# A linear recurrence with clipped state: the TensorE and SyncE programs written out without loops, no memset of the state between passes, first x rows requested earlier and laid over every third partition

## The chip, the cores and the metric

The kernel runs on one core of one Trainium2 chip. The metric is device time in microseconds (us) of one execution; less is better. "The time before" is the median of three runs. The profile is of one further execution of the same program.

## The reference, cut to what matters

Two layers run in sequence over x (64 batches, 128 positions, 512 channels). The change lies in the recurrence of the first. After a projection, a causal convolution and a layer norm, xn (64, 128, 1024) drives a scan over the 128 positions with a state of 16 x 1024 per batch, starting at zero:

```python
def step(h, inputs):
    ad, bd, xt, ct = inputs
    h = jnp.clip(h * ad[:, :, None] + bd[:, :, None] * xt[:, None, :], -10.0, 10.0)
    yt = jnp.einsum('bd,bdh->bh', ct, h)
    return (h, yt)
_, ys = jax.lax.scan(step, h0, (Ad..., Bd..., xn..., Cm...))
y = ys.transpose(1, 0, 2) + D * xn
return y * jax.nn.silu(gate) @ W_out.T
```

`gate` is the other half of the input projection. The second layer is an attention block; it is not touched.

## The kernel before, in words

The program is a chain of stages with a barrier of all engines between them: coefficients, the front (projection, convolution, norm), a preparation of the scan's small factors, the scan, a merge (output projection), and attention. The change is in the stage of the function `scan`.

A state tile has 128 partitions = 8 batches x 16 state channels, and 1024 columns. `GP = 2` such groups (g = 0, 1) run side by side, so that the 64 batches take `NPASS = 4` passes. A pass has 128 positions in `NTB = 16` blocks of `TB = 8` positions; n counts the 64 blocks. Names of the scan carry the prefix `sc_` in the rows.

For each position t and group g, TensorE computes the outer product bd x xt (`drive`: two matmuls into `bx_ps[g]`, a contraction over 48 rows, once for each half `dh` of the 1024 columns). VectorE then runs one custom instruction on 128x1024 that scales the old state, adds `bx_ps[g]` and clips (`state`); 1024 of them in all. TensorE reads the state back with the C factors four matmuls at a time (`read`, into `y_ps`). Each `bx_ps[g]` has one buffer, so `drive` of the next position waits for VectorE's step of the same group (`clipped`). Between the two drives of a position TensorE also does three matmuls of the gate projection (`gate_part`, twelve for each of its tiles), which needs `x_high` and `x_low`, a split of the float32 input `x_raw`. So TensorE's fixed order for one position is: drive g 0, three gate matmuls, drive g 1, read of the position before.

The 48 contraction rows hold three bf16 parts of B against three bf16 parts of x (`PAIRS`). For each block SyncE fetches `b_rows` (8 DMAs: `SPANS`, 16, 16, 8 and 8 rows for each dh, each source row broadcast), `x_rows` (6 DMAs of 256 KB: three windows of 16 rows for each dh), the small factors `kc`, the skip input `dx` (4 DMAs), and, each fourth block, a new `x_raw` of 1 MB. `x_rows` and `b_rows` are double-buffered by the parity `par` of n; SyncE asks for block n when TensorE has done the drives of block n - 2. GpSimd multiplies the fetched B rows by a mask that keeps the batch of each row (L749), spreads the C factors (`c_cols`, L755), adds `dx` to the finished y (L741) and splits `x_raw` (L731, L734). ScalarE copies y out of PSUM (L871), applies SiLU to the gate (L892) and issues the stores.

TensorE, GpSimd, ScalarE and SyncE hold eight blocks (`UNROLL = 8`) in a loop. TensorE and GpSimd have the first eight blocks written out ahead of their loop (`Fori(1, BODIES)`, seven turns); ScalarE and SyncE have a loop over passes with a loop of two turns in it. VectorE's program is written out in full. At the start of each pass VectorE waits until TensorE has read the last state of the pass before (`y_done`), then clears `state[:, 1]` with a memset (L853).

## Time and profile before

| | |
|---|---|
| time, median of 3 runs | 3939.57 us (3935.53 to 3942.89) |
| the profiled execution, its own time | 3941.66 us |
| its span in the trace | 3940.0 us |
| mean granted TensorE clock | 0.964 |
| scan: first VectorE step starts, last ends | 822.46 us, 2183.64 us |
| VectorE steps of the scan | 1024 |

The span runs from the first to the last instruction in the trace; 1.66 us of the execution's own time lie around it. Times within the profile are counted from the span's start. TensorE has two rows: PE (matmuls) and PEld (weight loads); SPq, ACTq and PEq are the queues that issue DMAs or branches on SyncE, ScalarE and TensorE.

### The profile page before, as it was taken

The page shows a single profiled execution, that of the slowest core. Times are in us where ns is not written, and L with a number is a line of the kernel's source. Part 1 is how long each engine was busy: PE and PEld are TensorE (multiplying, and loading weights), DVE is VectorE, ACT ScalarE, POOL GpSimd, SP SyncE. Part 2 cuts the span into 40 slices and gives each one's busy share as a digit, 9 for nine tenths or more (in the row PEclk, how much of TensorE's full clock was granted, in tenths as well). Part 3 has the DMA queues.
Part 4 walks back from the last instruction along what each step waited for, and adds up shares of the span by engine and source line. Part 5 has one row for each costly group of instructions (what it writes and reads, how often), then busy time and mean ns, then how long its engine had stood idle before and what let it go on. Part 6 is the DMA issues. An engine that isn't in the chain of part 4 may idle for free. (4 is left out here: it accounts for less than half of the span.)

```text
span 3940.0 us, 67683 instructions
## 1 busy us (share of the span) xinstructions
PE 3668.5 (93%) x22080; PEld 2199.3 (56%) x22120; DVE 2970.8 (75%) x3486; ACT 1396.2 (35%) x3618; POOL 1545.9 (39%) x1324
## 2 busy tenths in 40 slices
PE   8999998469999999999999799979999999999997
PEld 4555555423323332332333578867777777777776
DVE  5999999779989998998999655545665565656564
ACT  3666666301111111111111111114555555555554
POOL 2888888444445444445444400002122212221221
PEclk9999998579999999999999899989999999999999
DMA  3344433589988898987988666653323332223221
GB/s 130 145 152 158 150 148 139 160 150 188 196 171 179 183 186 165 198 172 171 186 174 179 252 237 238 243 196 87 97 94 88 94 97 93 88 90 100 91 77 54
DMA packets 296096, 590.64 MB, mean 150 GB/s; under 512 B 62048, under 2 KB 111824, under 8 KB 277968
## 3 DMA queue, kind: packets, MB, share of 16 engines
q1 hardware_dynamic: 243152, 487.29, 47.3%
q10 hardware_dynamic: 47616, 83.91, 7.6%
q0 software_dynamic: 5120, 16.78, 1.1%
q8 instruction: 116, 1.90, 0.2%
q14 instruction: 92, 0.75, 0.1%
HBM read 400.12 MB, written 187.70 MB: 149 GB/s over the span
## 5 line engine op out<-in xcount | busy, mean ns | idle before, releaser
L860 DVE CUSTOM_DVE_ANT_0 sc_state<-sc_state,sc_bx_ps,sc_kc 128x1024 f32<-128x1024 f32 x1024 | 1297.6, 1338 | 50.0 <-PE sc_bx_ps L786 47.4
L812 PE MATMUL sc_y_ps<-sc_state,sc_c_cols 128*32 128x512 f32 x4088 | 552.4, 613 | 0.0
L786 PEld LDWEIGHTS sc_bx_ps<-sc_x_rows,sc_b_rows 48*128 48x128 bf16 x2048 | 98.3, 93 | 702.0 <-DVE sc_state L860 441.5
L786 PE MATMUL sc_bx_ps<-sc_x_rows,sc_b_rows 48*128 48x512 bf16 x2048 | 404.7, 392 | 77.9 <-DMA sc_x_rows<-xparts 37.1
L258 PE MATMUL fr_xr_ps<-fr_xT,win 128*128 128x512 f32 x1024 | 463.7, 596 | 3.1 <-DVE fr_conv L297 1.0
L1490 ACT ACTIVATE at_probs<-at_scores,at_less 128x128 f32<-128x128 f32 x1024 | 362.2, 402 | 83.2 <-DVE at_less L1601 83.2
L892 ACT ACTIVATE sc_gate<-sc_gate_ps 128x512 f32<-128x512 f32 x128 | 76.5, 598 | 865.6 <-issue 624.6
L297 DVE SCALAR_TENSOR_TENSOR fr_conv<-fr_xr_ps,conv_w,fr_conv 128x508 f32<-128x508 f32 (+2 forms) x384 | 284.6, 741 | 75.3 <-ACT fr_conv L354 66.2
L258 PEld LDWEIGHTS fr_xr_ps<-fr_xT,win 128*128 128x128 f32 x1024 | 195.9, 191 | 211.8 <-issue 208.3
L1234 POOL TENSOR_TENSOR scales<-scales,at_x 128x512 f32<-128x512 f32 x64 | 81.3, 1270 | 501.3 <-DVE scales L1621 501.3
L749 POOL TENSOR_TENSOR sc_b_rows<-sc_b_rows,sc_mask 112x1024 bf16<-112x1024 bf16 x128 | 271.1, 2140 | 15.5 <-DMA sc_b_rows<-bparts 15.3
L755 POOL TENSOR_TENSOR sc_c_cols<-head_mask,sc_kc 128x128 f32<-128x128 f32 x256 | 94.5, 401 | 454.8 <-DMA sc_kc<-chunks 445.9
L741 POOL TENSOR_TENSOR sc_y<-sc_y_raw,sc_dx 128x512 f32<-128x512 f32 x128 | 164.2, 1283 | 247.0 <-ACT sc_y_raw L871 247.0
L1225 POOL TENSOR_TENSOR at_norm<-at_var,powers 128x1 f32<-128x1 f32 x64 | 41.5, 649 | 552.7 <-DVE at_var L1573 552.4
L1490 ACT ACTIVATION_READ_ACCUMULATOR at_probs<-at_scores,at_less 128x1 f32 x1024 | 248.1, 242 | 0.0
L1013 PE MATMUL me_sums<-me_w_high,me_z_high 128*128 128x512 f32 x512 | 213.5, 417 | 12.0 <-DVE me_z_low L1046 8.9
L1015 PE MATMUL me_sums<-me_w_low,me_z_high 128*128 128x512 f32 x512 | 202.7, 396 | 0.0
L1014 PE MATMUL me_sums<-me_w_high,me_z_low 128*128 128x512 f32 x512 | 202.4, 395 | 0.0
L1241 POOL TENSOR_TENSOR at_result<-at_result,scales 128x512 f32<-128x512 f32 x64 | 87.8, 1372 | 291.1 <-DVE at_result L1626 291.1
L1076 ACT ACTIVATE me_z_high<-me_z 128x512 fp32r<-128x512 f32 x128 | 81.1, 634 | 335.3 <-DVE me_z L1042 335.3
L798 PE MATMUL sc_gate_ps<-sc_x_high,w_high 128*128 128x512 f32 x512 | 193.9, 461 | 0.0
L420 POOL TENSOR_TENSOR fr_xn<-fr_xn,fr_rows 128x1024 f32<-128x1024 f32 x64 | 151.5, 2367 | 89.1 <-ACT fr_xn L374 89.1
(257 smaller groups left out, 7192.7 us busy)
## 6 DMA issues: line engine op xcount, KB each, us to landing
sc_x_rows<-xparts SPq DMA_DIRECT2D x384, 256.0 KB, 8.9
xparts<-fr_parts SPq DMA_DIRECT2D x384, 128.0 KB, 1.7
dx<-fr_dx SPq DMA_DIRECT2D x64, 512.0 KB, 2.6
sc_dx<-dx SPq DMA_DIRECT2D x256, 128.0 KB, 11.2
gate<-sc_gate ACTq DMA_DIRECT2D x128, 256.0 KB, 9.6
y<-sc_y ACTq DMA_DIRECT2D x256, 128.0 KB, 6.1
me_y<-y SPq DMA_DIRECT2D x32, 1024.0 KB, 9.2
me_gate<-gate SPq DMA_DIRECT2D x64, 512.0 KB, 7.0
```

Source lines behind the costliest of these rows:

```text
L258: mm = pe.matmul(xr_ps[c % 3][:].rearrange("p b t -> p (b t)"), win[:, i, c * P:(c + 1) * P], xT[:, par, i], start=False, stop=i == KC - 1)
L297: op = nc.vector.scalar_tensor_tensor(out=conv[:, c % 2, :, i:], in0=xr_ps[c % 3][:, :, 0:S - i], scalar=k["conv_w"][:, c, 3 - i:4 - i], i ...
L741: nc.gpsimd.tensor_tensor(y[:, u], y_raw[:, u], dx[:, par, u], ALU.add).then_inc(y_added, 1)
L749: op = nc.gpsimd.tensor_tensor(b_rows[:, par, g], b_rows[:, par, g], over(mask[:].unsqueeze(1), [ROWS, TB, P]), ALU.mult)
L786: mm = pe.matmul(bx_ps[g][:, dh * 512:(dh + 1) * 512], b_rows[rows, par, g, t], x_rows[rows, par, g, t * 512:(t + 1) * 512], start=True, s ...
L798: mm = pe.matmul(gate_ps[c % 2][:], w[:, part % KC, c * P:(c + 1) * P], x[:, half, part % KC], start=part == 0, stop=part == 11)
L812: mm = pe.matmul(y_ps[t // 4][rows, :], c_cols[:, at_par, g, t], state[:, t % 2, g, dh * 512:(dh + 1) * 512], start=t % 4 == 0, stop=t % 4 ...
L860: op = nc.vector._custom_dve(bass.dve_ops.TENSOR_ADD_SAT, out=state[:, t % 2, g], in0=state[:, 1 - t % 2, g], in1=bx_ps[g][:], s0=kc[:, pa ...
L1013: pe.matmul(sums[b][:], z_high[:, c % 4, cols], w_high[:, c], start=c == 0, stop=False)
L1014: pe.matmul(sums[b][:], z_low[:, c % 4, cols], w_high[:, c], start=False, stop=False)
L1015: mm = pe.matmul(sums[b][:], z_high[:, c % 4, cols], w_low[:, c], start=False, stop=c == DC - 1)
L1490: op = nc.scalar.activation(probs[:, b % 2, j, i * S:(i + 1) * S], scores[:, j, i], ACT.Exp, bias=less[:, i, j:j + 1], accum_out=total[:, ...
```

## The change

TensorE's and SyncE's programs of the scan are written out for all 64 blocks; every number in them is then a constant. GpSimd's and ScalarE's loops stay. VectorE's memset of the state and its wait for `y_done` at each pass go; the first step of a pass reads a one-column tile of zeros, broadcast, in place of the old state. The three windows of x rows and the B rows are interleaved: row r of window w lies on partition `64 * dh + 3 * r + w` and no longer on `64 * dh + 16 * w + r` (the mask on the host follows). For block 0 SyncE asks for the x rows ahead of its wait for `cleared` (VectorE's memset of part of `b_rows`), then for the B rows, then for `x_raw`. `x_high` of the first `x_raw` is made by ScalarE, and GpSimd masks the first B rows ahead of `x_low`; TensorE waits for `x_high` at the first gate matmul and for `x_low` only at the ninth of twelve.

```diff
-SPANS = [(0, 16, 0), (16, 16, 1), (32, 8, 2), (40, 8, 0)]
+SPANS = [(0, 0, 16, 0), (1, 0, 16, 1), (2, 0, 8, 2), (2, 8, 8, 0)]
...
+        zero = m.sb("zero", [P, 1])
...
         @block.sync
-            sp.wait_ge(cleared, 1)
-            sp.dma_start(x_raw[:], d["xT"][0]).then_inc(raw_loaded, 16)
...
+                        for w, first, count, pb in SPANS:
+                            rows = slice(64 * dh + NW * first + w, 64 * dh + NW * (first + count), NW)
...
-                        rows = slice(64 * dh + 16 * w, 64 * dh + 16 * w + 16)
-                        sp.dma_start(x_rows[rows, par], src[GB * slot:GB * slot + 16]).then_inc(x_loaded[par], 16)
+                            rows = slice(64 * dh + w, 64 * dh + KR, NW)
+                            sp.dma_start(x_rows[rows, par], src[GB * slot:GB * slot + 16]).then_inc(x_loaded[par], 16)
+
+                if n == 0:
+                    x_in()
+                    sp.wait_ge(cleared, 1)
+                    b_in()
+                    sp.dma_start(x_raw[:], d["xT"][0]).then_inc(raw_loaded, 16)
+                else:
+                    sp.wait_ge(driven, 2 * TB * n - 2 * TB + DRIVE_BIAS)
+                    b_in()
+                    x_in()
...
-            passes(sp, step)
+            for n in range(NPASS * NTB):
+                step(n)
...
         @block.gpsimd
+                if first and i == 0:
+                    split(0, 0)
                 pool.wait_ge(kc_loaded[par], 8 * same_parity(n, i) + 16)
...
-            split(0, 0)
...
         @block.tensor
-                            pe.wait_ge(raw_split, q + 2)
+                            pe.wait_ge(raw_copied, q + 1)
                         pe.wait_ge(gate_done, DC * q + c + 1)
+                    if part == 2 * KC and c == 0:
+                        pe.wait_ge(raw_split, q + 2)
...
-            for i in range(UNROLL):
-                step(i, i, i // 4, True)
-            with pe.Fori(1, BODIES) as body:
-                for i in range(UNROLL):
-                    step(i, UNROLL * body + i, 2 * body + i // 4, False)
+            for n in range(NPASS * NTB):
+                step(n % UNROLL, n, n // 4, n < UNROLL)
...
         @block.vector
-                if n % NTB == 0:
-                    dv.wait_ge(y_done, TB * n + Y_BIAS)
-                    nc.vector.memset(state[:, 1], 0.0).then_inc(zeroed, 1)
-                    dv.wait_ge(zeroed, n // NTB + 1)
...
-                        op = nc.vector._custom_dve(..., in0=state[:, 1 - t % 2, g], in1=bx_ps[g][:],
+                        op = nc.vector._custom_dve(..., in0=over(zero[:], [P, DI]) if n % NTB == 0 and t == 0 else state[:, 1 - t % 2, g], in1=bx_ps[g][:],
...
         @block.scalar
+            act.wait_ge(raw_loaded, 16)
+            nc.scalar.activation(x_high[:, 0], x_raw[:], ACT.Copy).then_inc(raw_copied, 1)
             passes(act, step)
```

Three places in the order of the instructions. The first is the end of TensorE's loop body before: the last position of a block, then the branch back (a MATMUL row is one instruction unless it carries a count; brackets name the semaphores it waits for).

```order
L786 MATMUL sc_bx_ps<-sc_x_rows,sc_b_rows 128x512 [waits sc_clipped]
L786 MATMUL sc_bx_ps<-sc_x_rows,sc_b_rows 128x512
L798 MATMUL sc_gate_ps<-sc_x_low,w_high 128x512 x3
L783 REGISTER_ALU
L786 MATMUL sc_bx_ps<-sc_x_rows,sc_b_rows 128x512 [waits sc_clipped]
L786 MATMUL sc_bx_ps<-sc_x_rows,sc_b_rows 128x512
L812 MATMUL sc_y_ps<-sc_state,sc_c_cols 32x512 [waits sc_clipped]
L812 MATMUL sc_y_ps<-sc_state,sc_c_cols 32x512 x3
L828 REGISTER_ALU
L828 COMPARE_AND_BRANCH
```

In the changed program the same point of the sixteenth block is followed by the next block's first drive, which waits on constants:

```order
L803 MATMUL sc_bx_ps<-sc_x_rows,sc_b_rows 128x512 [waits sc_clipped]
L803 MATMUL sc_bx_ps<-sc_x_rows,sc_b_rows 128x512
L831 MATMUL sc_y_ps<-sc_state,sc_c_cols 32x512 [waits sc_clipped]
L831 MATMUL sc_y_ps<-sc_state,sc_c_cols 32x512 x3
L803 MATMUL sc_bx_ps<-sc_x_rows,sc_b_rows 128x512 [waits sc_clipped,sc_b_masked,sc_x_loaded0]
L803 MATMUL sc_bx_ps<-sc_x_rows,sc_b_rows 128x512
L817 MATMUL sc_gate_ps<-sc_x_high,w_high 128x512 [waits sc_gate_done,sc_raw_copied]
L817 MATMUL sc_gate_ps<-sc_x_high,w_high 128x512 x2
```

The register instructions and the branch are gone, and nothing stands between the last `read` and the next `drive`.

The second place is SyncE at the start of the scan, before (the rows up to the loop's entry) and after. The DMAs of the first block follow in the order B, x, kc before.

```order
L690 UNCONDITIONAL_BRANCH [waits barrier_Pool_Activation_PE_DVE_SP_release]
L693 DMA sc_x_raw<-in_xT 128x2048 [waits sc_cleared]
L681 UNCONDITIONAL_BRANCH
L682 UNCONDITIONAL_BRANCH
L682 ISA
L702 ISA [waits sc_driven]
```

```order
L691 UNCONDITIONAL_BRANCH [waits barrier_Pool_Activation_PE_DVE_SP_release]
L713 DMA sc_x_rows<-xparts 16x2x4096 x6
L705 DMA sc_b_rows<-bparts 16x2x1024 [waits sc_cleared]
L705 DMA sc_b_rows<-bparts 16x2x1024
L705 DMA sc_b_rows<-bparts 8x2x1024 x2
L705 DMA sc_b_rows<-bparts 16x2x1024 x2
L705 DMA sc_b_rows<-bparts 8x2x1024 x2
L719 DMA sc_x_raw<-in_xT 128x2048
L725 DMA sc_kc<-chunks 128x48 [waits sc_y_done]
L728 DMA sc_x_raw<-in_xT 128x2048 [waits sc_raw_split]
```

The x rows have moved from behind `x_raw` and the B rows to the front, ahead of the wait for `cleared`; `x_raw` has moved behind the B rows.

The third place is GpSimd at the start of the scan, before and after.

```order
L731 TENSOR_TENSOR sc_x_high<-sc_x_raw,powers 128x2048 [waits sc_raw_loaded,sc_cleared,sc_mask_ready]
L734 TENSOR_TENSOR sc_x_low<-sc_x_raw,sc_x_high 128x2048 [waits sc_raw_copied]
L749 TENSOR_TENSOR sc_b_rows<-sc_b_rows,sc_mask 112x1024 [waits sc_b_loaded0]
L749 TENSOR_TENSOR sc_b_rows<-sc_b_rows,sc_mask 112x1024
L755 TENSOR_TENSOR sc_c_cols<-head_mask,sc_kc 128x128 [waits sc_y_done,sc_kc_loaded0]
L755 TENSOR_TENSOR sc_c_cols<-head_mask,sc_kc 128x128 x3
```

```order
L765 TENSOR_TENSOR sc_b_rows<-sc_b_rows,sc_mask 112x1024 [waits sc_b_loaded0,sc_cleared,sc_mask_ready]
L765 TENSOR_TENSOR sc_b_rows<-sc_b_rows,sc_mask 112x1024
L750 TENSOR_TENSOR sc_x_low<-sc_x_raw,sc_x_high 128x2048 [waits sc_raw_copied]
L773 TENSOR_TENSOR sc_c_cols<-head_mask,sc_kc 128x128 [waits sc_y_done,sc_kc_loaded0]
L773 TENSOR_TENSOR sc_c_cols<-head_mask,sc_kc 128x128 x3
```

The mask of the first B rows has moved from third to first; the making of `x_high` has gone to ScalarE; `x_low` now stands behind the mask and ahead of `c_cols`.

## Rows read from the trace of the kernel before

**Rows 1.** The page: busy time of each engine, share of the span, instructions.

```profile
PE 3668.5 (93%) x22080; PEld 2199.3 (56%) x22120; DVE 2970.8 (75%) x3486; ACT 1396.2 (35%) x3618; POOL 1545.9 (39%) x1324
```

**Rows 2.** Timeline of VectorE over the scan: start, duration, instruction, count, idle before.

```profile
822.46 1.34 DVE L860 CUSTOM_DVE_ANT_0 sc_state<-sc_state,sc_bx_ps,sc_kc 128x1024 f32<-128x1024 f32 x1 [20.16 <-PE sc_bx_ps L786]
...
829.26 2.59 DVE L860 CUSTOM_DVE_ANT_0 sc_state<-sc_state,sc_bx_ps,sc_kc 128x1024 f32<-128x1024 f32 x2 [0.96 <-PE sc_bx_ps L786]
832.17 12.61 DVE L860 CUSTOM_DVE_ANT_0 sc_state<-sc_state,sc_bx_ps,sc_kc 128x1024 f32<-128x1024 f32 x10 [0.32 <-issue]
845.12 303.78 DVE L860 CUSTOM_DVE_ANT_0 sc_state<-sc_state,sc_bx_ps,sc_kc 128x1024 f32<-128x1024 f32 x240 [0.34 <-PE sc_bx_ps L786]
1159.22 1.76 DVE L853 MEMSET sc_state<- 128x2048 f32 x1 [10.32 <-PE sc_y_ps L812]
...
1328.87 1.34 DVE L860 CUSTOM_DVE_ANT_0 sc_state<-sc_state,sc_bx_ps,sc_kc 128x1024 f32<-128x1024 f32 x1 [4.49 <-PE sc_bx_ps L786]
...
2122.86 60.78 DVE L860 CUSTOM_DVE_ANT_0 sc_state<-sc_state,sc_bx_ps,sc_kc 128x1024 f32<-128x1024 f32 x48 [1.00 <-DMA sc_kc<-chunks]
```

**Rows 3.** Timeline of TensorE's matmuls around the second branch back.

```profile
1328.09 0.61 PE L786 MATMUL sc_bx_ps<-sc_x_rows,sc_b_rows 48*128 48x512 bf16 x2 [4.24 <-issue]
...
1338.26 0.39 PE L786 MATMUL sc_bx_ps<-sc_x_rows,sc_b_rows 48*128 48x512 bf16 x2
1338.58 0.96 PE L798 MATMUL sc_gate_ps<-sc_x_low,w_high 128*128 128x512 f32 x3
1339.47 0.39 PE L786 MATMUL sc_bx_ps<-sc_x_rows,sc_b_rows 48*128 48x512 bf16 x2
1339.79 1.06 PE L812 MATMUL sc_y_ps<-sc_state,sc_c_cols 128*32 128x512 f32 x8
1340.79 0.39 PE L786 MATMUL sc_bx_ps<-sc_x_rows,sc_b_rows 48*128 48x512 bf16 x2
```

**Rows 4.** Waits over the whole span: idle us in total, times, longest.

```profile
PE sc_bx_ps L786 <- issue: 29.6, 6, 5.7
```

**Rows 5.** Timeline of ScalarE after the branch back at the fourth pass.

```profile
1848.83 1.46 ACTq L877 DMA_DIRECT2D y<-sc_y  x2
1859.29 1.28 ACT L892 ACT_TABLE_LOAD   x1 [12.04 <-PE sc_gate_ps L798]
```

**Rows 6.** Timeline of GpSimd after its second branch back.

```profile
1310.21 1.28 POOL L741 TENSOR_TENSOR sc_y<-sc_y_raw,sc_dx 128x512 f32<-128x512 f32 x1 [3.82 <-ACT sc_y_raw L871]
1311.45 4.23 POOL L749 TENSOR_TENSOR sc_b_rows<-sc_b_rows,sc_mask 112x1024 bf16<-112x1024 bf16 x2
```

**Rows 7.** SyncE's own waits: what for, us in total, times, longest.

```profile
SPq L693 <- DVE sc_b_rows L842: 2.3, 1, 2.3
```

**Rows 8.** Timeline of all engines at the scan's start.

```profile
799.69 0.35 SPq L693 DMA_DIRECT2D sc_x_raw<-in_xT  x1
...
800.75 3.40 SPq L702 DMA_DIRECT2D sc_b_rows<-bparts  x8
804.43 3.15 SPq L708 DMA_DIRECT2D sc_x_rows<-xparts  x6
...
809.10 4.50 POOL L734 TENSOR_TENSOR sc_x_low<-sc_x_raw,sc_x_high 128x2048 fp32r<-128x2048 f32 x1
813.55 4.19 POOL L749 TENSOR_TENSOR sc_b_rows<-sc_b_rows,sc_mask 112x1024 bf16<-112x1024 bf16 x2
...
821.65 0.61 PE L786 MATMUL sc_bx_ps<-sc_x_rows,sc_b_rows 48*128 48x512 bf16 x2 [35.60 <-DMA sc_x_rows<-xparts]
821.85 1.48 POOL L755 TENSOR_TENSOR sc_c_cols<-head_mask,sc_kc 128x128 f32<-128x128 f32 x4 [4.11 <-DMA sc_kc<-chunks]
```

**Rows 9.** Busy time and DMA by stretch; last two numbers are DMA share, GB/s.

```profile
806.00:821.00 15.00, 0.00 (x0) 0.00 (x0) 0.00 (x0) 0.00 (x0) 11.66 (x4) 0.50 1.05 128
...
1354.00:1366.00 12.00, 12.00 (x73) 3.84 (x72) 12.00 (x11) 1.45 (x3) 7.16 (x4) 1.00 1.00 136
```

**Rows 10.** Groups by line, of ScalarE in the front stage.

```profile
L384 ACT ACTIVATE fr_squares<-fr_xn 128x1024 f32<-128x1024 f32 x64 | 66.9, 1046 | 0.0
```

More of the change, by code:

```diff
@@ new lines, in _, with step, b_in, x_in @@
+            NW = len(WINDOWS)
+            def step(n):
+                p, at, par, q = n // NTB, n % NTB * TB, n % 2, n // 4
+                batches, positions = slice(GP * GB * p, GP * GB * (p + 1)), slice(at, at + TB)
+                groups = slice(GP * p, GP * (p + 1))
+                def b_in():
+                    for dh in range(2):
+                        for w, first, count, pb in SPANS:
+                            rows = slice(64 * dh + NW * first + w, 64 * dh + NW * (first + count), NW)
+                            src = d["bparts"][pb:pb + 1, groups, positions]
+                            sp.dma_start(b_rows[rows, par].rearrange("b g t c -> b g (t c)"),
+                                         over(src.rearrange("o g t c -> o g (t c)"), [count, GP, TB * P])).then_inc(b_loaded[par], 16)
+                def x_in():
+                    for dh in range(2):
+                        src = d["xparts"][dh, 3 * GB * GP * p:3 * GB * GP * (p + 1), positions].rearrange("(g r) t c -> r g (t c)", g=GP)
+                        for w, slot in enumerate(WINDOWS):
+                            rows = slice(64 * dh + w, 64 * dh + KR, NW)
[9 more added lines that the diff above has]
+                    x_in()
@@ L727, in split @@
             def split(q, half):
-                pool.wait_ge(raw_loaded, 16 * q + 16)
-                reached(pool, gate_made, DC * q - DC + GATE_BIAS)
-                nc.gpsimd.tensor_tensor(x_high[:, half].rearrange("p c n -> p (c n)"), x_raw[:].rearrange("p c n -> p (c n)"),
-                                        over(k["powers"][:, 3:4], [P, KC * 4 * S]), ALU.mult).then_inc(raw_copied, 1)
+                if not (isinstance(q, int) and q == 0):
+                    pool.wait_ge(raw_loaded, 16 * q + 16)
+                    reached(pool, gate_made, DC * q - DC + GATE_BIAS)
+                    nc.gpsimd.tensor_tensor(x_high[:, half].rearrange("p c n -> p (c n)"), x_raw[:].rearrange("p c n -> p (c n)"),
+                                            over(k["powers"][:, 3:4], [P, KC * 4 * S]), ALU.mult).then_inc(raw_copied, 1)
                 pool.wait_ge(raw_copied, q + 1)
@@ L859, in _ @@
                         dv.wait_ge(driven, 2 * TB * n + 2 * t + g + 1 + DRIVE_BIAS)
-                        op = nc.vector._custom_dve(bass.dve_ops.TENSOR_ADD_SAT, out=state[:, t % 2, g], in0=state[:, 1 - t % 2, g], in1=bx_ps[g][:],
+                        op = nc.vector._custom_dve(bass.dve_ops.TENSOR_ADD_SAT, out=state[:, t % 2, g], in0=over(zero[:], [P, DI]) if n % NTB == 0 and t == 0 else state[:, 1 - t % 2, g], in1=bx_ps[g][:],
                                                    s0=kc[:, par, 0, g, t:t + 1], s1=kc[:, par, 1, g, t:t + 1])
@@ L1754 @@
         for half in range(2):
-            pick_mask[64 * half + b:64 * half + KR:GB, b] = 1.0
+            for window in range(len(WINDOWS)):
+                for row in (b, b + GB):
+                    pick_mask[64 * half + len(WINDOWS) * row + window, b] = 1.0
         for t in range(4):
```

23 lines of the change are left out of this document (6 added, 17 removed).

## The prediction

> **What bounds the kernel now.** I read the page first, then the timeline of VectorE over the scan, then TensorE's timeline at the gaps. The page puts PE at 93% of the span and VectorE at 75% [rows 1], an average over stages that says little about the scan. The scan's own timeline shows a long stretch without a gap: 240 VectorE steps from 845.12 in 303.78 us [rows 2]. A step lasts 1.34 us but the next begins before its end, so the pace is (303.78 - 1.34) / 239 = 1.265 us, or 20.25 us for a block of 16 steps. VectorE can go a little faster: ten steps in 12.61 us make 1.252 [rows 2]. TensorE explains the rest. One position of it, from drive to drive, is 1338.26 to 1340.79 = 2.53 us, with starts 0.32, 0.89, 0.32 and 1.00 us apart for drive, gate, drive and read, and no idle time in it [rows 3]. Half of 2.53 is 1.265. So in the steady scan TensorE's fixed order sets the pace, with VectorE just behind it, and anything that halts TensorE moves the end by its whole length: VectorE can make up only 0.013 us a step.
>
> Such halts are what the change is about. TensorE's drives waited six times for nothing that the profile shows, 29.6 us in all and 5.7 at most [rows 4]. Six is the number of times that its loop of seven turns branches back. One of them ends at 1328.09, after 4.24 us, directly behind the branch [rows 3]. None lies in the 240 steps from 845.12, which hold the rest of the written-out blocks, the entry into the loop and its first turn (blocks 1 to 15): straight code of either kind runs without a halt, and only the branch back costs.
>
> **The sum of the repeated stalls.** From 845.12 to the last step's end (2122.86 + 60.78 = 2183.64) are 1338.5 us for 1008 steps [rows 2]. At the undisturbed pace they need 1007 x 1.2654 + 1.34 = 1275.6 us. The difference, 62.9 us, is all that stalls cost after the first block. One wait in it is for kc, 1.00 us [rows 2]; I leave it in. The other 61.9 us belong to the six branches, and come in two kinds. In the middle of a pass VectorE idles 4.49 us [rows 2] and loses a further 2 to 3 us, since TensorE restarts with drives of 0.61 us in place of 0.39 [rows 3]. At the start of a pass the same branch is followed by the chain that VectorE's memset makes: last read, y_done, memset of 1.76 us, first step, `clipped`, next drive; VectorE idles 10.32 us ahead of the first of these memsets [rows 2].
>
> The changed TensorE program has no branch between blocks, and the first step of a pass waits only for what every step waits for. Both kinds go: **-62 us**. The reading of a broadcast zero in 8 of 1024 steps I take as free: same instruction, same 128x1024 output. If it were as slow as the memset is long (1.76 against 1.34), it would be 8 x 0.42 = 3 us; if it read faster, TensorE's 2.53 us would still set the pace.
>
> What hides behind the TensorE halt today and comes next? ScalarE's and GpSimd's loops still branch back. After a branch at a pass ScalarE issues its last store at 1848.83 and starts the gate's SiLU at 1859.29, released by TensorE's matmuls [rows 5]: its branch lies within these 10 us. TensorE needs that tile's bank again only when the next block begins, 20.25 us after this one began, and the tile was made in its fourth position, 10 us after: about 10 us to spare. GpSimd branches ahead of block 24's work, within 3.82 us that it idles for ScalarE's copy, and has masked block 24's B rows by 1311.45 + 4.23 = 1315.7 [rows 6]; TensorE would need them, without its halt, near 1328.87 - 4.49 = 1324.4 [rows 2]: 8.7 us to spare. Both covers hold, and I cost them at 0. SyncE's DMAs of all blocks now have constant addresses and no register work; it was waiting for TensorE before, so that gives nothing.
>
> **The start of the scan.** Before: SyncE waits 2.3 us for `cleared` [rows 7] and asks for `x_raw` at 799.69, for B at 800.75, for x from 804.43 to 807.58; the first drive runs at 821.65, having waited for the x rows [rows 8], and VectorE starts at 822.46 [rows 2]. In between, from 806 to 821 us, the DMA engines count as fully busy and move 128 GB/s [rows 9]. That is six transfers of 256 KB, each into 16 neighbouring partitions: 1.57 MB / 128 = 12.3 us of it. In the steady scan x moves at 136 GB/s beside full engines too [rows 9].
>
> After: SyncE starts at 799.69 - 2.3 = 797.4. The six x requests end at 800.6 and the eight of B at 804.0 (3.15 and 3.40 us [rows 8]). How fast x now lands no row shows. Bounds: the present 128 GB/s (12.3 us), and the issue time of 3.15 us. I take twice the present rate, 6.1 us, because 16 rows over 46 partitions share whatever is narrow in 16 neighbours with fewer others. Then x has landed at about 804.5, B at 806.5 (2 us behind it, bounded by the 3.4 us of its issue), and `x_raw` and kc at 809.5. GpSimd masks B (4.19 us [rows 8]) until 810.8; first drive 811, first VectorE step 811.8. ScalarE's copy of `x_raw` I size from a 128x1024 ACTIVATE of 1.05 us [rows 10], twice it: 2.1 us, until 811.6, so the first gate matmul hardly waits. GpSimd then makes `x_low` (4.50) until 816.1 and `c_cols` (1.48) until 817.6 [rows 8]. TensorE's first read needs `c_cols`, and everything behind it waits: it stands in order ahead of the drives of position 2. The clock is at 1.2 GHz there (granted 0.50 [rows 9]), so I size this read at 1.9 us, not quite twice the 1.00 of [rows 3]; those drives come at 819.5 and the fifth VectorE step at about 820.3; it was at 829.26 [rows 2]. **-9 us**. The first drive gains 10.6, and 1.6 of it is lost to `x_low` standing ahead of `c_cols`.
>
> The Trainium skill ("SBUF — State Buffer", on the DMA port swizzle) says that a transfer is bound by the SBUF ports its partitions reach, 27.2 GB/s each, four for 16 neighbours. The row's 128 GB/s lies above the 109 that this gives, so the rule holds only roughly here; by it the new rows reach eight ports, 218 GB/s, and x would take 7.2 us, which makes the start gain 8 us and not 9.
>
> Block 1 is next in line. SyncE goes on only when `x_low` is made (816.1): `x_raw` 0.4, dx 2.9, B 3.4, x 3.2 us of issue [rows 8], so kc is asked for near 827 and lands behind x near 831; block 1 begins near 836. It fits, with 5 us to spare.
>
> Sum: 62 + 9 = 71. The profiled execution took 3941.7 us; 71 less is 3870.7, and the median of the runs lies 2.1 below it, so 3868.6, which I give as 3869.
>
> **The rivals.**
> (a) The x rows land no faster than now; the source side, rows far apart in memory, could be the narrow part. Then x lands at 810.5, B at 812.5, the mask ends at 816.7, `x_raw` has landed and is copied by 817.3, `x_low` at 821.8, `c_cols` at 823.3, fifth step at 826. The start gains 3 us and not 9: 3875. No row decides between the two; what favours my case is that `x_raw`, with pieces of like size into 128 partitions, landed ahead of this stretch in a few us [rows 8].
> (b) A branch of ScalarE or GpSimd comes through. The six halts of TensorE average 29.6 / 6 = 4.9 us [rows 4]; if another engine's took their place at half to full size, 15 to 29 us come back: 3884 to 3898. The covers of 9 to 10 us above speak against it.
> (c) Slower: the written-out TensorE program has to be fetched as it runs, and each block could halt for code as a branch does now. One halt of 4.24 us [rows 3] in each of the 48 blocks that came out of later turns would cost 204 us: about 4072. It decides from 71 / 4.24 = 17 halts on. Against it: blocks 1 to 15 had none. The Trainium skill ("Runtime: NRT & Kernel Launch", Instruction fetch mechanics) has it that straight code is prefetched in sequence and only a taken branch outside a small window waits for its target; by that rule too (c) should not come.
> (d) More than this: kc's wait goes, the restart at the low clock is shorter, the first read is not late, or VectorE's 1.252 us becomes the pace (13 us over 1008 steps): 3855 to 3861.
>
> **How the numbers follow.** My forecast 0.60, with its own range 3861 to 3876 (start gain between 2 and 11 us, the zero operand's 3 us, and a few us of other stages). Rival (a) 0.15, (b) 0.13, (c) 0.04, (d) 0.05, and 0.03 for no change, where the loop entry I took as proof is a special case. The range 3859 to 3886 holds my case, (a), part of (b) and (d), about 0.84. A measurement of this kernel tells some 0.2% from no change, 8 us; faster by more than that has 0.93, within it 0.03, slower 0.04.
>
> **What the profile of the changed kernel would show.** No TensorE drive waiting on "issue" in the scan; VectorE without gaps over a few tenths of a us after the first block, about 1276 us from its 17th step to the last; no VectorE memset of 1.76 us at passes; a DMA rate of about 250 GB/s while x lands (128 would mean (a)); GpSimd's order mask, `x_low`, `c_cols` at the start with TensorE's first read just behind. The prediction is wrong if VectorE's pace in straight stretches is no longer 1.265, if gaps of 2 us or more remain each eighth block, or if another stage moves by more than 3 us.

## The result and the profile after

The changed kernel took **3880.62 us** (median of 4 runs, 3878.33 to 3881.31), beside 3938.70 for the kernel before on the same chip (4 runs, 3935.53 to 3942.89): ratio 0.9848, 95% interval 0.9832 to 0.9863. That is 58.1 us less; 71 were forecast (3869 us, with a range of 3859 to 3886). The profiled execution took 3878.33 us with a span of 3876.7, and 3941.66 before; those two stand 63.3 us apart, because the one of before lies 3.0 above its median and the one of after 2.3 below. The kernel before took between 3934 and 3943 us on the chips used here, so each experiment's time stands beside that of before on its own chip.

The page's busy times hardly changed. Beside [rows 1] they say little about the scan:

```profile
PE 3647.6 (94%) x22120; PEld 2192.4 (57%) x22120; DVE 2963.8 (76%) x3483; ACT 1396.2 (36%) x3619; POOL 1541.6 (40%) x1323
```

Timeline of VectorE in the changed kernel, from the scan's first memset (L858) on; to be read beside [rows 2]:

```profile
796.12 1.76 DVE L858 MEMSET sc_b_rows<- 32x2048 uint32 x1 [0.77 <-PEq L457]
...
817.19 1.34 DVE L874 CUSTOM_DVE_ANT_0 sc_state<-sc_zero,sc_bx_ps,sc_kc 128x1024 f32<-128x1024 f32 x1 [18.81 <-PE sc_bx_ps L803]
...
823.80 2.59 DVE L874 CUSTOM_DVE_ANT_0 sc_state<-sc_state,sc_bx_ps,sc_kc 128x1024 f32<-128x1024 f32 x2 [0.80 <-PE sc_bx_ps L803]
826.71 12.61 DVE L874 CUSTOM_DVE_ANT_0 sc_state<-sc_state,sc_bx_ps,sc_kc 128x1024 f32<-128x1024 f32 x10 [0.32 <-issue]
844.24 1.34 DVE L874 CUSTOM_DVE_ANT_0 sc_state<-sc_state,sc_bx_ps,sc_kc 128x1024 f32<-128x1024 f32 x1 [4.92 <-PE sc_bx_ps L803]
846.23 1.34 DVE L874 CUSTOM_DVE_ANT_0 sc_state<-sc_state,sc_bx_ps,sc_kc 128x1024 f32<-128x1024 f32 x1 [0.64 <-PE sc_bx_ps L803]
...
1149.64 2.59 DVE L874 CUSTOM_DVE_ANT_0 sc_state<-sc_zero,sc_bx_ps,sc_kc 128x1024 f32<-128x1024 f32 x2
...
1157.56 316.10 DVE L874 CUSTOM_DVE_ANT_0 sc_state<-sc_state,sc_bx_ps,sc_kc 128x1024 f32<-128x1024 f32 x250 [0.29 <-issue]
...
1805.52 316.10 DVE L874 CUSTOM_DVE_ANT_0 sc_state<-sc_state,sc_bx_ps,sc_kc 128x1024 f32<-128x1024 f32 x250 [0.29 <-issue]
```

Two things are to be seen. The pass begins at 1149.64 with two steps that read the zero tile, with no idle time ahead of them and none behind; where there had been 10.32 us before a memset there is nothing, and 250 steps run in one piece across the places where TensorE's loop had branched. And there is a gap that was not there: 4.92 us ahead of 844.24, the 17th step, the first of block 1 (blocks count from 0).

TensorE's waits in the scan, over the whole span (idle us in total, times, longest), and its row at the new gap:

```profile
PE sc_bx_ps L803 <- POOL sc_b_rows L765: 32.1, 1, 32.1
PE sc_bx_ps L803 <- DMA sc_x_rows<-xparts: 4.9, 1, 4.9
PE sc_y_ps L831 <- POOL sc_c_cols L773: 1.1, 1, 1.1
```

```profile
843.46 0.61 PE L803 MATMUL sc_bx_ps<-sc_x_rows,sc_b_rows 48*128 48x512 bf16 x2 [4.93 <-DMA sc_x_rows<-xparts]
```

The first of these is the first drive. Before, it waited last for the x rows [rows 8]; now it waits for GpSimd's mask of the B rows. The row of [rows 4], 29.6 us on "issue", has no successor.

What follows a halt costs time too. In the 5 us behind the branch that ends at 1328.09 before, the granted clock was 0.50 (1.2 GHz), after 4 to 5 us in which TensorE stood still, and a pair of drive matmuls took 0.61 us in place of 0.39 [rows 3]. Behind the new gap of the changed kernel the same shows. The two stretches, before and after (the number ahead of the last two is the granted clock):

```profile
1328.00:1333.00 5.00, 4.91 (x17) 1.35 (x17) 2.68 (x2) 0.17 (x1) 0.00 (x0) 0.50 1.02 163
```

```profile
843.40:848.00 4.60, 4.54 (x17) 1.34 (x17) 2.68 (x2) 0.00 (x0) 4.30 (x6) 0.53 1.11 218
```

This is what is called the restart below. SyncE and GpSimd at the scan's start, beside [rows 8], and the DMA rate, beside [rows 9]:

```profile
795.63 3.93 SPq L713 DMA_DIRECT2D sc_x_rows<-xparts  x6
799.60 5.40 SPq L705 DMA_DIRECT2D sc_b_rows<-bparts  x8
805.04 0.43 SPq L719 DMA_DIRECT2D sc_x_raw<-in_xT  x1
805.52 0.47 SPq L725 DMA_DIRECT2D sc_kc<-chunks  x1
820.81 0.33 SPq L728 DMA_DIRECT2D sc_x_raw<-in_xT  x1
821.19 2.52 SPq L733 DMA_DIRECT2D sc_dx<-dx  x4
823.75 5.43 SPq L705 DMA_DIRECT2D sc_b_rows<-bparts  x8
829.22 3.82 SPq L713 DMA_DIRECT2D sc_x_rows<-xparts  x6
```

```profile
812.09 4.20 POOL L765 TENSOR_TENSOR sc_b_rows<-sc_b_rows,sc_mask 112x1024 bf16<-112x1024 bf16 x2 [63.89 <-DMA sc_b_rows<-bparts]
816.24 4.54 POOL L750 TENSOR_TENSOR sc_x_low<-sc_x_raw,sc_x_high 128x2048 fp32r<-128x2048 f32 x1
820.74 1.48 POOL L773 TENSOR_TENSOR sc_c_cols<-head_mask,sc_kc 128x128 f32<-128x128 f32 x4
```

```profile
798.00:807.00 9.00, 0.00 (x0) 0.00 (x0) 0.38 (x14) 0.00 (x0) 0.00 (x0) 0.50 1.07 149
```

Between 805.99 and 820.81 SyncE asks for nothing: it stands at the wait for `raw_split`, which GpSimd gives when `x_low` is made (816.24 + 4.54). Everything for block 1 is behind it, and meanwhile the DMA engines run dry (the last two numbers, share and GB/s):

```profile
815.00:818.00 3.00, 1.61 (x5) 0.96 (x5) 0.81 (x1) 1.07 (x1) 3.00 (x2) 0.50 0.00 0
818.00:821.00 3.00, 3.00 (x11) 1.11 (x9) 2.38 (x3) 0.00 (x0) 3.00 (x2) 0.60 0.00 0
```

Time from request to landing (the last number, us) of the first and of the last x request of block 0, asked for at 795.63 and 798.97:

```profile
sc_x_rows<-xparts SPq DMA_DIRECT2D x1, 256.0 KB, 5.0
```

```profile
sc_x_rows<-xparts SPq DMA_DIRECT2D x1, 256.0 KB, 10.5
```

The front stage sets the scan's start anew in each execution, so all kernels are compared from the stage's first VectorE memset, that of `b_rows` (797.90 before, 796.12 after). All columns are worked out from VectorE timelines, in us:

| kernel | first step | 17th step | 17th step to the end of the last | time | beside before |
|---|---|---|---|---|---|
| before | 24.56 | 47.22 | 1338.5 | 3938.70 | |
| after | 21.07 | 48.12 | 1277.4 | 3880.62 | 3938.70 |
| e1_te_flat | 24.88 | 47.03 | 1296.2 | 3899.35 | 3938.21 |
| e2_zero_only | 25.32 | 47.55 | 1318.5 | 3920.49 | 3938.21 |
| e3_flat_zero | 24.89 | 48.07 | 1275.8 | 3879.56 | 3938.21 |
| e4_raw_later | 20.92 | 43.43 | 1275.5 | 3874.06 | 3938.21 |
| e5_dense | 21.68 | 48.92 | 1278.3 | 3880.15 | 3937.68 |
| e6_padded | 20.96 | 47.85 | 1277.6 | 3880.35 | 3937.68 |
| e7_cols_first | 20.76 | 41.67 | 1275.5 | 3872.02 | 3937.68 |
| e8_dense_all | 21.49 | 43.79 | 1277.1 | 3875.36 | 3937.68 |
| e9_b_first | 21.76 | 46.55 | 1275.5 | 3873.37 | 3934.22 |
| e10_b_between | 18.67 | 40.63 | 1275.5 | 3869.23 | 3934.22 |
| e11_near_source | 20.88 | 43.26 | 1275.5 | 3871.81 | 3942.79 |
| e12_wide_rows | 16.05 | 37.53 | 1275.7 | 3868.30 | 3942.79 |

The times of e11 and e12, and of before beside them, are single runs; all others are medians of 4 to 9.

### The profile page after: what moved, and what is told of

It is laid out like the page before. It is cut to its first block and busy times, and to the rows that moved or that the text cites. A ratio compares the mean times of both kernels' runs of the same rounds, so it can differ in the third digit from the quotient of the medians.

```text
span 3876.7 us, 64241 instructions
## 1 busy us (share of the span) xinstructions
PE 3647.6 (94%) x22120; PEld 2192.4 (57%) x22120; DVE 2963.8 (76%) x3483; ACT 1396.2 (36%) x3619; POOL 1541.6 (40%) x1323
```

## The experiments

**One half of the repeated stalls at a time.** The loop of TensorE written out, all else as before:

```diff
-            with pe.Fori(1, BODIES) as body:
-                for i in range(UNROLL):
-                    step(i, UNROLL * body + i, 2 * body + i // 4, False)
+            for n in range(NPASS * NTB):
+                step(n % UNROLL, n, n // 4, n < UNROLL)
```

> The kernel before with one edit: TensorE's program of the scan without its loop. The memset of the state at each pass stays, SyncE's loops and rows and order stay. My theory (the branch back costs TensorE about 4.9 us each time, and at a pass the memset's chain comes on top of it): the three stalls in the middle of a pass, 6.8 to 7.7 us each, go to nothing, and the three at a pass keep only the chain last read, memset, first step, about 6 us each. Gain about 62 - 18 = 44 us, so about 3895 us; TensorE's six waits for issue (29.6 us) are gone. Rival (branch and memset hide each other at a pass): the stalls at a pass stay at 12 to 13 us, gain about 22 us, 3917 us.

Ratio 0.9904 (0.9889 to 0.9919), 38.9 us less by the medians, and 42.3 from the 17th step to the last in the traces; 44 were expected. TensorE's waits on "issue" are gone. VectorE at block 13 and at the second pass:

```profile
1088.71 2.60 DVE L857 CUSTOM_DVE_ANT_0 sc_state<-sc_state,sc_bx_ps,sc_kc 128x1024 f32<-128x1024 f32 x2 [1.27 <-PE sc_bx_ps L786]
...
1152.02 1.76 DVE L850 MEMSET sc_state<- 128x2048 f32 x1 [2.52 <-PE sc_y_ps L812]
...
1157.99 1.34 DVE L857 CUSTOM_DVE_ANT_0 sc_state<-sc_state,sc_bx_ps,sc_kc 128x1024 f32<-128x1024 f32 x1 [0.32 <-PE sc_bx_ps L786]
1160.50 108.90 DVE L857 CUSTOM_DVE_ANT_0 sc_state<-sc_state,sc_bx_ps,sc_kc 128x1024 f32<-128x1024 f32 x86 [1.17 <-PE sc_bx_ps L786]
1269.69 60.45 DVE L857 CUSTOM_DVE_ANT_0 sc_state<-sc_state,sc_bx_ps,sc_kc 128x1024 f32<-128x1024 f32 x48 [0.29 <-issue]
```

The stalls in mid-pass are gone. At the pass the memset's chain alone costs 2.52 + 1.76 us and then a restart (0.32, 1.17). Beside e3 below, which has neither branch nor memset, e1 needs 1296.2 - 1275.8 = 20.4 us more; 1.27 of them are the gap at block 13, which leaves 6.4 for each of three passes. The other half, the memset replaced by the zero tile and the loops kept:

```diff
-                if n % NTB == 0:
-                    dv.wait_ge(y_done, TB * n + Y_BIAS)
-                    nc.vector.memset(state[:, 1], 0.0).then_inc(zeroed, 1)
-                    dv.wait_ge(zeroed, n // NTB + 1)
...
+                        ... in0=over(zero[:], [P, DI]) if n % NTB == 0 and t == 0 else state[:, 1 - t % 2, g] ...
```

> The kernel before with the other edit alone: no memset and no wait for the last read at a pass, the first step reads the broadcast zero; all loops stay. My theory: the three stalls at a pass shrink from about 13 us to those in the middle of a pass (7 to 7.7 us), gain 16 to 18 us, so about 3921 us, and the gap ahead of the first step of a pass is about 5 to 6 us, as long as TensorE's branch. Rival (the memset hides behind the branch): gain under 3 us, 3936 us or more.

Ratio 0.9955 (0.9939 to 0.9970), 17.7 us less (20.0 in the traces, from the 17th step on), as expected. TensorE's six waits are still there, and the first step of a pass now shows the branch alone, at the size of the one in mid-pass:

```profile
PE sc_bx_ps L787 <- issue: 29.4, 6, 5.1
```

```profile
1152.99 1.34 DVE L860 CUSTOM_DVE_ANT_0 sc_state<-sc_zero,sc_bx_ps,sc_kc 128x1024 f32<-128x1024 f32 x1 [4.95 <-PE sc_bx_ps L787]
...
1323.14 1.34 DVE L860 CUSTOM_DVE_ANT_0 sc_state<-sc_state,sc_bx_ps,sc_kc 128x1024 f32<-128x1024 f32 x1 [5.40 <-PE sc_bx_ps L787]
```

**Both, with the old rows and the old start.** Both edits above and SyncE written out; 16 neighbouring partitions per copy, and `x_raw`, B, x as before.

> The kernel before with TensorE's and SyncE's programs without loops and without the memset, but with the old rows (windows of 16 neighbours) and the old order at the start of the scan. My theory: all six stalls go and the start is as before: 62 us less, 3877 us, the 17th VectorE step 47.2 us after VectorE's first memset of the scan, as before, with no gap at block 1. So this would be 3 to 4 us faster than the full change, whose new start order and rows then cost more than they bring. SyncE's issues of the B rows tell what slows them in the full change (0.67 us each against 0.32): 0.32 here means the row step of three, 0.67 means constant addresses. Rival (the gap of 5 us at block 1 comes from the written-out SyncE program): it shows here too, and the time is 3881 to 3885 us.

Ratio 0.9848 (0.9834 to 0.9861), the same as the whole change. So the other part of the change, the new start and the new rows, brought nothing here, and it cost less than was expected too: e3 was to be 3 to 4 us faster than the whole change and is 1.1 faster by the medians, 1.6 in the scan of the traces, which the noise covers. Block 1 starts with a gap of 0.86 us and not of 5, so the written-out SyncE program is not what makes the gap of the changed kernel. From the 17th step on, e3 needs 1275.8 us, the undisturbed pace that was worked out beforehand (1275.6). SyncE's requests, with constants as in the changed kernel but dense rows:

```profile
799.28 3.11 SPq L704 DMA_DIRECT2D sc_b_rows<-bparts  x8
802.43 2.65 SPq L710 DMA_DIRECT2D sc_x_rows<-xparts  x6
```

Beside 5.40 and 3.93 after the change, it is the partition step of three, and not the written-out program, that lengthens the issue; e5, which differs from the changed kernel in the rows alone, shows 3.11 and 2.69.

**The second raw x request moved behind block 1's loads.** To the changed kernel:

```diff
-                if n % 4 == 0:
-                    sp.wait_ge(raw_split, q + 2)
-                    sp.dma_start(x_raw[:], d["xT"][q + 1]).then_inc(raw_loaded, 16)
+                def raw_in():
+                    sp.wait_ge(raw_split, q + 2)
+                    sp.dma_start(x_raw[:], d["xT"][q + 1]).then_inc(raw_loaded, 16)
+                if n % 4 == 0 and n > 0:
+                    raw_in()
                 sp.wait_ge(y_added, 2 * n + 1)
...
+                if n == 1:
+                    raw_in()
```

> The full change with one request moved: SyncE asks for the second x_raw, which waits until GpSimd has split the first, after block 1's loads and no longer ahead of them. My theory (SyncE stood at that wait until 820.8 us and so asked for block 1's x rows from 829 us on, which then were late): block 1's rows are asked for by about 818 us, the wait of TensorE for x rows (4.9 us) and the slow restart behind it go, 6 to 7 us less than the full change, about 3874 us. Rival (the x rows' transfer or the 5.4 us issue of B is what makes them late, whatever the order): under 2 us, 3879 us.

Ratio 0.9837 (0.9823 to 0.9850), 3874.06 us. SyncE asks for block 1 at 810.72 and 816.13 instead of 823.75 and 829.22, and VectorE runs through the 17th step:

```profile
810.72 5.37 SPq L705 DMA_DIRECT2D sc_b_rows<-bparts  x8
816.13 3.80 SPq L713 DMA_DIRECT2D sc_x_rows<-xparts  x6
```

```profile
826.26 2.59 DVE L878 CUSTOM_DVE_ANT_0 sc_state<-sc_state,sc_bx_ps,sc_kc 128x1024 f32<-128x1024 f32 x2 [1.28 <-PE sc_bx_ps L807]
829.16 21.38 DVE L878 CUSTOM_DVE_ANT_0 sc_state<-sc_state,sc_bx_ps,sc_kc 128x1024 f32<-128x1024 f32 x17 [0.31 <-issue]
```

The edit moves two things at once, SyncE's wait and the 1 MB of the raw x, which stood ahead of block 1's rows. The 1 MB is not the cause: in the changed kernel it has landed 5.1 us behind its request of 820.81, near 825.9, before the first x row of block 1 is asked for at 829.22, while the wait left the DMA engines idle from 815 to 821.

```profile
sc_x_raw<-in_xT SPq DMA_DIRECT2D x1, 1024.0 KB, 5.1
```

So the gap at block 1 was SyncE's wait in order, and it cost 48.12 - 43.43 = 4.7 us to the 17th step and 1.9 of restart behind it.

**The changed kernel with dense rows** (dense: the 16 partitions of a copy are neighbours). `rows = slice(64 * dh + 16 * w, 64 * dh + 16 * w + 16)` for x, B and mask likewise, the new order kept.

> The changed kernel with one part undone: each copy's 16 partitions of x and B are neighbours again, as before the change; the order of SyncE's requests at the start stays the new one. What is in dispute: what the spreading is worth, and whether it or the order of the requests is behind the long issue times. Theory A (the row step of three costs issue time and hardly helps the transfer): B's eight requests are issued in about 3.2 us instead of 5.4, x's in about 2.6 instead of 3.9, the x rows arrive at about 130 GB/s instead of 149, the second raw x request still stands before block 1's x rows, the wait of TensorE at block 1 shrinks from 4.9 us by the 3.5 us of issue, and the time is 3877 to 3880. Rival B (spreading is what brings block 0 in early): the first VectorE step comes 1.5 us or more later after the stage's first memset than the 21.07 us of the changed kernel, and the time is 3881 to 3884.

3880.15 us, ratio 0.9852 (0.9837 to 0.9868): neither theory. The issue is short as A said, but x comes in at 132 GB/s, the mask starts at 16.58 us behind the stage's memset instead of 15.97, and the first step comes 0.6 us later than with spread rows (B wanted 1.5). VectorE's idle time at block 1 is 3.33 us instead of 4.92, less of a cut than A's 3.5. The two effects of the spreading, a slower issue and a faster transfer, nearly cancel as long as the SyncE wait is there (0.5 us by the medians; the scan of the trace is 1.8 us longer with dense rows).

**Padding the source.** The copy of x with 516 positions a row instead of 512.

> The changed kernel with the copy of x in memory padded: each of its rows is 516 positions long instead of 512, four never written or read, so that the 16 sources of one request no longer lie a power of two apart. In dispute: why the spread rows come at 149 GB/s and not at twice the 128 of the dense ones. Rival (the source's pitch is the limit): the x rows of the start come at 200 GB/s or more, the mask on GpSimd starts 2 us or more earlier, and the time falls by 2 us or more, to 3878 or less. Theory (something else than the source's pitch is the limit): the rate stays at 145 to 155 GB/s and the time at 3880 to 3881.

3880.35 us (0.9854, 0.9839 to 0.9870), and 159 GB/s between 798 and 807; the next kernel, without the padding, shows 159 as well. The rival wanted 200 GB/s or more, so the power of two in the source is not the limit. The 149 and the 159 of kernels with the same x requests show how far one such window varies; it begins 1.9 us behind the stage's memset in one and 1.1 in the other.

**C columns ahead of `x_low`.** To e4, GpSimd's `split(0, 0)` moved behind the making of `c_cols`.

> The kernel of the run before that moved the second raw x request, and in block 0 GpSimd makes the C columns ahead of the low part of x instead of behind it. There, TensorE waited 1.30 us at the first read for the columns, which stood behind the 4.55 us of the low part. Theory: the columns take 1.1 us and come before TensorE asks, the low part ends 1.1 us later than now, at which TensorE's first product with it is not reached or waits under 1 us, so the start is 0.3 to 1.3 us shorter and the time 3873, against 3874.06. Rival: the wait moves whole to the low part, and the time is 3874.

3872.02 us (0.9833, 0.9820 to 0.9847), 17th step at 41.67 instead of 43.43. Neither the read nor the product with `x_low` waits now:

```profile
819.64 1.34 DVE L878 CUSTOM_DVE_ANT_0 sc_state<-sc_zero,sc_bx_ps,sc_kc 128x1024 f32<-128x1024 f32 x1 [0.63 <-PE sc_bx_ps L807]
820.89 30.29 DVE L878 CUSTOM_DVE_ANT_0 sc_state<-sc_state,sc_bx_ps,sc_kc 128x1024 f32<-128x1024 f32 x24
```

**The same with dense rows.**

> The kernel of the run above (second raw x request behind block 1's loads, C columns first) with the 16 partitions of each copy neighbours again. Theory A (the row step only costs issue time): B's rows are asked for 1.3 us earlier and issued in 3.2 us instead of 5.4, the mask starts 1 to 3 us earlier, and the time is 3871 to 3873. Rival B (the transfer of x, slower when dense, is what block 0 waits for): the mask starts no earlier, or later, and the time is 3873 to 3876.

3875.36 us (0.9840, 0.9827 to 0.9854), 3.3 us above e7, on the same chip, though the two ranges overlap a little (3872.36 to 3877.38, and 3871.09 to 3872.91). In the trace the mask starts later (16.38 instead of 15.66), the 17th step comes 2.1 us later, and a gap of 1.7 us stands ahead of block 5, where TensorE waits for x rows. Theory A fell: once SyncE no longer stands at the wait, the slower transfer of dense rows counts and their shorter issue doesn't.

```profile
922.13 0.39 PE L807 MATMUL sc_bx_ps<-sc_x_rows,sc_b_rows 48*128 48x512 bf16 x2 [1.51 <-DMA sc_x_rows<-xparts]
```

Window 798 to 807 of e8 and of e7:

```profile
798.00:807.00 9.00, 0.00 (x0) 0.00 (x0) 0.77 (x15) 0.00 (x0) 0.00 (x0) 0.50 1.04 132
```

```profile
798.00:807.00 9.00, 0.00 (x0) 0.00 (x0) 1.14 (x15) 0.00 (x0) 0.00 (x0) 0.50 1.04 159
```

**B ahead of x.** To e7, block 0's requests in the order B, x, raw x.

> The kernel with the C columns first (3872.02 us), with the first requests in another order: B's rows (the half that the clearing doesn't touch ahead of the wait for it), then x's, then the raw x. There, asked for in the order x, B, raw x, GpSimd's mask starts at 812.57, 15.66 us behind the stage's first memset, TensorE starts at 816.86, and the raw x is in at 815.22. In dispute: whether asking for x first, as the change does, is the right order. Theory (B must come first, since 4.2 us of mask follow it and nothing follows x): B's eight requests are out about 5.5 us after the stage's memset, the mask starts 9 to 11 us behind it and is over at 13 to 15; x needs about 10 us from its first request at 5.5 and lands at 15 to 17, so the first VectorE step comes 17 to 19 us behind the memset instead of 20.76; ScalarE's copy behind the raw x may then hold the gate product back to the present time, so the time is 3869 to 3872. Rival (the requests share their engines, so x that is asked for later lands as much later): the first VectorE step is at 20.5 or later, and the time is 3872 to 3875.

3873.37 us (0.9842, 0.9829 to 0.9856): the rival. GpSimd masks at 6.87 us behind the stage's memset, earlier than thought, but x is in only at 18.9 and the raw x at 21.4, and the gate product waits 3.89 us for ScalarE's copy of it. With all of B ahead of all of x the first step comes 1.0 us later than in e7 and the 17th 4.9 later.

**Half of x, B, raw x, half of x.**

```diff
-                    x_in()
+                    x_in((0,))
+                    b_in((1,))
                     sp.wait_ge(cleared, 1)
-                    b_in()
+                    b_in((0,))
                     sp.dma_start(x_raw[:], d["xT"][0]).then_inc(raw_loaded, 16)
+                    x_in((1,))
```

> As the run before, in the order first half of x, B, raw x, second half of x. Theory: the half of x uses the time until the clearing is done, the mask starts 10 to 12 us behind the stage's memset, the raw x lands about 14 us behind it and its copy is over at 16, ahead of the second half of x at 16 to 17; the first VectorE step comes at 17 to 18.5 instead of 20.76 and nothing waits behind it, so the time is 3869 to 3871. Rival (block 1's requests on SyncE stand behind the same fourteen and the raw x, so what is won ahead of block 0 is lost at block 1): the steps of block 0 start earlier but a wait of TensorE for rows of block 1 shows at the 17th, and the time is 3872.

3869.23 us (3867.94 to 3872.81). Its kernel before, on that chip, took 3934.22, so the ratio is 0.9833 (0.9820 to 0.9847), that of e7. The mask starts at 9.60 and the raw x is in at 12.55, both a little earlier than the theory had it; the first step comes at 18.67, 0.2 beyond its bound, and the 17th 1.04 us ahead of e7's, with no wait at block 1. By the trace it is the better one; by time the two can't be told apart. Both are ahead of the changed kernel in the traces, where the scan takes 1317.2 us (e7) and 1316.1 (e10) from the stage's memset to the last step's end, against 1325.5. Of the times, the intervals of the ratios overlap (e7's 0.9820 to 0.9847, the change's 0.9832 to 0.9863), but the slowest run of e7, 3872.91, lies below the fastest of the change, 3878.33, while before differed by 1 us between their chips.

**What limits the x rows.** Two kernels differ from e7 in block 0's source or destination. Both put other data into block 0 than the reference has, so they tell of time alone, and each ran once. First the source: 16 pieces of 8192 bytes that follow one another.

```diff
-                    x_in()
+                    for dh in range(2):
+                        for w in range(3):
+                            rows = slice(64 * dh + w, 64 * dh + KR, NW)
+                            src = d["xparts"][dh, 2 * w:2 * w + 2].rearrange("g (r t) c -> r g (t c)", t=TB)
+                            sp.dma_start(x_rows[rows, par], src).then_inc(x_loaded[par], 16)
```

> To find why x rows come at about 150 GB/s in packets of 8192 bytes that take 0.95 us each, where packets of the same size of the raw x take 0.3 to 0.5 us. The kernel with the C columns first, in which block 0 (its first six requests alone) takes its x rows from other places of the copy: 16 pieces of 8192 bytes that follow one another, instead of pieces from 16 rows of the copy; the destinations and sizes are as they were. The data of block 0 are not the reference's, the amount is. Theory (the destination side is the limit): the packets still take about 0.95 us and the rate between 798 and 807 us stays at 145 to 165 GB/s. Rival (the scattered source is the limit): packets of 0.3 to 0.6 us, 220 GB/s or more, and the mask starts 2 us earlier or more. Time under the theory about 3872 us.

151 GB/s, mask 15.77 us behind the stage's memset (e7: 15.66), 3871.81 us: the scattered source isn't it. Then the destination, two requests in place of six (the counter that TensorE waits on is raised for the four that are missing):

```diff
-                    x_in()
+                    for g in range(GP):
+                        src = d["xparts"][0, 7 * g:7 * g + 7].rearrange("s (r t) c -> (s r) (t c)", t=TB)
+                        sp.dma_start(x_rows[:, par, g], src).then_inc(x_loaded[par], 16)
```

> As the run before, with block 0's x rows asked for in two requests, each of which fills all 112 partitions of one group (224 packets of 8192 bytes instead of 192, from pieces that follow one another), instead of six that fill 16 partitions of both groups. The data of block 0 are not the reference's. Theory (what limits is that one request fills few partitions): packets of 0.3 to 0.6 us, as for the raw x, which fills 128 partitions, 220 GB/s or more between 798 and 807 us, and, with 2.6 us less of issue, B's requests and the mask 2 to 4 us earlier. Rival (neither source nor destination, but what else is on the queues at that time, or packets of a larger row): about 150 GB/s again, as with the six requests.

```profile
795.95 1.76 DVE L864 MEMSET sc_b_rows<- 32x2048 uint32 x1 [0.77 <-PEq L457]
...
812.00 1.34 DVE L881 CUSTOM_DVE_ANT_0 sc_state<-sc_zero,sc_bx_ps,sc_kc 128x1024 f32<-128x1024 f32 x1 [13.69 <-PE sc_bx_ps L809]
```

```profile
798.00:807.00 9.00, 0.00 (x0) 0.00 (x0) 0.31 (x14) 0.00 (x0) 0.10 (x1) 0.50 0.98 273
```

At 273 GB/s the window moved 273 x 9.00 = 2.46 MB, more than the 1.84 MB of these x rows, so part of it is B and the raw x. The first 4 us of it, e7 and then e12:

```profile
798.00:802.00 4.00, 0.00 (x0) 0.00 (x0) 1.14 (x15) 0.00 (x0) 0.00 (x0) 0.50 1.08 178
```

```profile
798.00:802.00 4.00, 0.00 (x0) 0.00 (x0) 0.31 (x14) 0.00 (x0) 0.00 (x0) 0.50 1.04 291
```

Between 802 and 807, e7 falls to 144 GB/s and e12 to 259. GpSimd starts the mask at 10.95 instead of 15.66 and VectorE starts at 16.05 instead of 20.76. What a request looks like at its destination is the limit: six requests into 16 partitions with two pieces each, against two requests into 112 partitions with one piece each. Which part of it counts (few partitions, two pieces to one partition, or more and smaller requests) was not told apart.

## Why the prediction was right, and where it was off

- **The stalls at the branches, -62 us: right.** From the 17th step to the last, 1338.5 us became 1277.4, 61.1 less. The changed kernel still holds 1.9 us of restart behind the new gap at block 1; without it (e3, e4) the gain is 62.7 to 63.0. e1 and e2 give the two kinds apart, 42.3 and 20.0 in the traces, and together the whole. The pace of 1.265 us a step held ((316.10 - 1.34) / 249 = 1.264), and the zero tile costs nothing: two steps that read it take 2.59 us, as two others do.
- **The covers of ScalarE and GpSimd: right.** TensorE's matmuls wait for GpSimd only at the start of the scan, and never for ScalarE; rival (b) did not come.
- **Rival (c), halts for code: did not come.** 48 more blocks written out show none. The Trainium skill's rule on the fetch of straight code ("Runtime: NRT & Kernel Launch", Instruction fetch mechanics) agrees with this trace: no TensorE wait on "issue" in the scan's drives, where there were six.
- **The start, -9 us: too large, by 5.3.** The fifth step came at 27.68 us behind the stage's memset, and at 829.26 - 797.90 = 31.36 before: 3.7 us gained. The failed step is "I take twice the present rate, 6.1 us". x came at 149 GB/s and not at 256: its last rows landed at 798.97 + 10.5 = 809.5, which is 13.4 us behind the stage's memset, where the sum has 6.6 (804.5). So the mask started at 15.97 us and not at 8.7. Of the 6.8 us that x was late, 4.5 are the rate (1.57 MB in 10.6 us and not in 6.1); the rest lies ahead of the first landing, 5.0 us behind its request; the sum has 1 us there that it doesn't explain. B landed 2.6 us behind x where 2 were taken; its longer issue (5.40 us instead of 3.40) is not on the path, since e5 issues B in 3.11 and masks no earlier (16.58). By the fifth step 5.3 of the 7.3 are left, in part because the first read took 1.07 us and not 1.9. Rival (a) had the size, 3 us for the start; its cause, rows far apart in memory, was wrong, as e6 and e11 show. Order and wait chain were as worked out: mask, `x_low`, `c_cols` in a row, TensorE's read 1.1 us late behind them.
- **The sign in favour of the fast rate was real and read too widely.** The prediction pointed to `x_raw`, which lands in a few us; its landing stands in no row that it cites, but GpSimd's work on it starts at 805.42 before, 5.7 us behind its request. `x_raw` goes into 128 partitions in one request, and e12, with requests near to that form, is the run that shows the high rate; 16 partitions three apart gained little.
- The Trainium skill's port rule ("SBUF — State Buffer") gave 218 GB/s for the spread rows and 109 for neighbours. Measured were 149 to 159, and 128 to 132: the direction is right, the factor of two is not.
- **"Block 1 is next in line. ... It fits, with 5 us to spare": wrong, by 9.9 us.** Counted from the stage's memset, x was to land at 33.1 us (831) and came at 47.3 (843.4), 14.2 later: `x_low` was ready 6.5 late (the start's error again), the requests took 12.2 us instead of 9.9 (820.81 to 833.04), and x landed 10.4 us behind them instead of 5.0. From the first x request (829.22) that is 14.2 us, much as the 13.8 of block 0 (795.63 to 809.5): the same rate that the sum took too high. TensorE needed it at 42.4 (838.5) and not at 38.1 (836), 4.3 later, so 5 us to spare became 4.9 missing. Between the fifth and the 17th step this cost 20.44 - 15.86 = 4.6 us. e4 shows the mechanism: without SyncE's wait ahead of block 1, all of it returns.
- **The signs.** Of those named beforehand, the pace, the missing waits on "issue" and memsets, and GpSimd's order came. The DMA rate of about 250 GB/s did not, nor did a scan without gaps behind the first block.

Together: 71 - 5.3 - 4.6 - 0.9 = 60.2, the scan's gain in the profiled executions (1385.7 to 1325.5 from the memset to the last step's end); the medians differ by 58.1. The median of 3880.62 lies in the range of 3859 to 3886, but outside the 3861 to 3876 that the forecast gave its own case, and no single rival describes it. The range held because the large term, worked out from a difference of rows, was sound; the two terms that rested on a rate no row showed were not. The start in all brought nothing: the 17th step comes at 48.12 us against 47.22 before.

## What to carry to other kernels

Where an in-order engine sets the pace, count its taken branches and what each costs in restart too; writing the loop out returned all of it here. When a first wait is removed from a queue that issues in order, follow that queue to the next block's loads: a wait for something not yet needed, left in front of them, took back all that the new start gained (e3 and the whole change are equal; e4, without that wait, is 6.6 us better than the change). Here one request into 112 partitions with one piece each brought the first step forward more (16.05 us) than any order tried of requests that fill 16 (18.67 at best).

## What the runs showed of the hardware that was not expected

- A request whose destination partitions lie three apart takes longer to issue: 5.40 us for eight with 16x2x1024 and 8x2x1024 elements against 3.11 dense, both with constant addresses; for six of 16x2x4096, 3.93 against 2.65.
- Between 798 and 807 us, pieces of 8192 bytes into SBUF moved at 132 GB/s into 16 neighbours (e5, e8) and at 149 to 159 into 16 partitions three apart (after, e6, e7, e11); with 112 partitions and one piece each (e12) the same window, B and raw x included, shows 273. The DMA engines counted as fully busy every time (share 0.98 to 1.07). A full DMA share is therefore no sign of a full transfer rate.
